# First expert layer of a graph network: PSUM banks handed out anew, result products over 128 partitions, no unread products

### What does this kernel compute?

```python
logits = xf @ router_w.T + router_b        # xf: 6250 x 256, normalised; 32 experts
idx = jnp.argmax(logits, axis=-1)          # one expert for each node
h = jax.nn.relu(jnp.einsum('nd,ndh->nh', xf, W1[idx]) + b1[idx])    # 64 hidden
out = jax.nn.relu(jnp.einsum('nh,nhd->nd', h, W2[idx]) + b2[idx])
x = x + out
```

### Which lines change?

PSUM banks 0 to 3 now hold the transposed rows of a turn's four tiles, banks 4 and 5 the hidden products in turn, and 6 and 7 the results in turn. The waits follow the banks: a hidden or a result product waits for the reader of the one two before it. The result product runs over 128 partitions instead of 64. For that, the upper 64 partitions of the hidden tile are set to zero once, and W2 is loaded a second time into its upper 64 partitions. The unread products are gone.

```diff
--- before.py
+++ after.py
@@ -1400,10 +1400,11 @@
         xn, xnT = space[:, 0:XN, :], space[:, XN:XN + 2, :]
         rw_n, rw = s.sb("router_natural", [E0, D]), s.sb("router", [P, DC, E0])
         rb = s.sb("router_bias", [P, E0])
-        w2 = s.sb("w2", [F0, E0, D])
+        x_bank, h_bank, y_bank = (lambda u: bank[u]), (lambda u: bank[4 + u % 2]), (lambda u: bank[6 + u % 2])
+        w2 = s.sb("w2", [P, E0, D])
         b1_n, b1, b2 = s.sb("b1_rows", [E0, F0]), s.sb("b1_T", [F0, E0]), s.sb("b2", [P, E0, D])
         x = b2[:, 0:AHEAD * CH, :].rearrange("p (n t) f -> p n t f", n=AHEAD)
-        hT = s.sb("hidden_T", [F0, 4, P])
+        hT = s.sb("hidden_T", [P, 4, P])
         router, loaded, loaded_b, rw_ps, rw_ok = (s.sem(n) for n in ("router_loaded", "weights_loaded", "biases_loaded", "router_in_psum", "router_ready"))
         x_in = [s.sem(f"x_loaded{u}") for u in range(AHEAD)]
         dve, mean_ok, node_ok, stat_ok, var_ok, sd_ok = (s.sem(n) for n in ("dve", "mean_ready", "x_ready", "stats_ready", "var_ready", "sd_ready"))
@@ -1411,7 +1412,7 @@
         written = [s.sem(f"xn_written{u}") for u in range(XN)]
         route_ok, w1_hi, w1_ok = s.sem("route_ready"), s.sem("w1_high"), s.sem("w1_split")
         tile_in = [s.sem(f"tile_loaded{u}") for u in range(8)]
-        out_ok = Landed(s, "y_written", 4)
+        out_ok, below_ok = Landed(s, "y_written", 4), s.sem("zeros_below")
         x_ps = Count(s, "x_in_psum", 8)
         x_hi, x_ok, h_ps, h_ok, y_ps, y_add, y_ok = (Count(s, n, 4) for n in (
             "xT_high", "xT_split", "hidden_T_in_psum", "hidden_T_ready", "y_in_psum", "y_biased", "y_ready"))
@@ -1424,6 +1425,8 @@
         @block.gpsimd
         def _(pool):
             route.pool()
+            nc.gpsimd.memset(hT[F0:P, :, :], 0.0).then_inc(below_ok, 1)
+            pool.wait_ge(below_ok, 1)
             for t in range(NT):
                 n, u = divmod(t, CH)
                 if u == 0:
@@ -1453,7 +1456,8 @@
                     sp.wait_ge(node_ok, (c + 1) * CH)
                     load_x(c + AHEAD)
                 if c == 2:
-                    sp.dma_start(w2[:, :, :], a["L0_ffn_W2"].rearrange("e h d -> h e d")).then_inc(loaded_b, 16)
+                    for r in range(0, P, F0):
+                        sp.dma_start(w2[r:r + F0, :, :], a["L0_ffn_W2"].rearrange("e h d -> h e d")).then_inc(loaded_b, 16)
                 for t in range(c * CH, (c + 1) * CH):
                     sp.wait_ge(xn_ok, t + 1)
                     sp.dma_start(k.xn0[(t + 1) * P:(t + 2) * P, :], xn[:, t % XN, :]).then_inc(written[t % XN], 16)
@@ -1497,14 +1501,14 @@
 
             def columns(t, u):
                 x_ps.done(act, t)
-                nc.scalar.activation(xT[0][:, u, :], bank[2 * u + 1][:, D:2 * D], ACT.Copy, scale=XS).then_inc(x_hi.sem, 1)
+                nc.scalar.activation(xT[0][:, u, :], x_bank(u)[:, 0:D], ACT.Copy, scale=XS).then_inc(x_hi.sem, 1)
             for u in range(4):
                 columns(u, u)
             with act.Fori(0, T // 4) as i:
                 e = registers(nc, mybir.EngineType.Activation, route.expert[0:1, bass.ds(i * 4, 4)], E0 - 1)
                 for u in range(4):
                     h_ps.done(act, i * 4 + u)
-                    nc.scalar.activation(hT[:, u, :], bank[2 * u][0:F0, 0:P], ACT.Relu, bias=col(b1, e[u]), scale=1.0 / (XS * WS)).then_inc(h_ok.sem, 1)
+                    nc.scalar.activation(hT[0:F0, u, :], h_bank(u)[0:F0, 0:P], ACT.Relu, bias=col(b1, e[u]), scale=1.0 / (XS * WS)).then_inc(h_ok.sem, 1)
                 for u in range(4):
                     columns(i * 4 + 4 + u, u)
                 for u in range(4):
@@ -1589,12 +1593,12 @@
             v.sem_inc(route_ok, 1)
             for n in (x_ok, y_add):
                 n.start(v)
-            v.wait_ge(loaded_b, 2 * 16)
+            v.wait_ge(loaded_b, 3 * 16)
             all_written(v)
 
             def column_rest(t, u):
                 x_hi.done(v, t)
-                nc.vector.scalar_tensor_tensor(xT[1][:, u, :], bank[2 * u + 1][:, D:2 * D], XS, xT[0][:, u, :], ALU.mult, ALU.subtract).then_inc(x_ok.sem, 1)
+                nc.vector.scalar_tensor_tensor(xT[1][:, u, :], x_bank(u)[:, 0:D], XS, xT[0][:, u, :], ALU.mult, ALU.subtract).then_inc(x_ok.sem, 1)
             for u in range(4):
                 column_rest(u, u)
             with v.Fori(0, T // 4) as i:
@@ -1604,7 +1608,7 @@
                 for u in range(4):
                     y_ps.done(v, i * 4 + u)
                     out_ok.slot(v, i, u)
-                    nc.vector.tensor_tensor(y[:, u, :], bank[2 * u + 1][:, 0:D], col(b2, e[u]), ALU.add).then_inc(y_add.sem, 1)
+                    nc.vector.tensor_tensor(y[:, u, :], y_bank(u)[:, 0:D], col(b2, e[u]), ALU.add).then_inc(y_add.sem, 1)
 
         @block.tensor
         def _(pe):
@@ -1641,7 +1645,8 @@
             route.slot_rows(pe)
             pe.wait_ge(route_ok, 1)
             pe.wait_ge(w1_ok, 1)
-            pe.wait_ge(loaded_b, 2 * 16)
+            pe.wait_ge(loaded_b, 3 * 16)
+            pe.wait_ge(below_ok, 1)
             passes = ((0, 0), (0, 1), (1, 0))
             for n in (x_ps, h_ps, y_ps):
                 n.start(pe)
@@ -1651,36 +1656,26 @@
                 u = slot % 4
                 pe.wait_ge(tile_in[slot], (i + 1) * 16)
                 for c in range(DC):
-                    last = nc.tensor.transpose(bank[2 * u + 1][:, D + c * P:D + (c + 1) * P], taken(slot)[:, c * P:(c + 1) * P], k.ident[:, :])
+                    last = nc.tensor.transpose(x_bank(u)[:, c * P:(c + 1) * P], taken(slot)[:, c * P:(c + 1) * P], k.ident[:, :])
                 last.then_inc(x_ps.sem, 1)
-
-            def unread(m):
-
-                for _ in range(m):
-                    nc.tensor.matmul(bank[0][:, P:2 * P], k.ident[:, :], k.ident[:, :], start=True, stop=True)
 
             def four(n, i, half):
 
                 e = registers(nc, mybir.EngineType.PE, route.expert[0:1, bass.ds(n, 4)], E0 - 1)
                 for u in range(4):
-                    h_ok.slot(pe, n + u)
-                    if u == 0:
-                        unread(2)
                     x_ok.done(pe, n + u)
+                    h_ok.slot(pe, n + u + 2)
                     for part, (pw, px) in enumerate(passes):
                         for c in range(DC):
-                            last = nc.tensor.matmul(bank[2 * u][0:F0, 0:P], col(w1[pw][:, c], e[u]), xT[px][:, u, c * P:(c + 1) * P],
+                            last = nc.tensor.matmul(h_bank(u)[0:F0, 0:P], col(w1[pw][:, c], e[u]), xT[px][:, u, c * P:(c + 1) * P],
                                                     start=(part == 0 and c == 0), stop=(part == 2 and c == DC - 1))
                     last.then_inc(h_ps.sem, 1)
                 for u in range(4):
-                    y_add.slot(pe, n + u)
                     turn(i + half, 4 * (1 - half) + u)
                 for u in range(4):
                     h_ok.done(pe, n + u)
-                    if u == 0:
-                        unread(4)
-                    x_ok.done(pe, n + 4 + u)
-                    nc.tensor.matmul(bank[2 * u + 1][:, 0:D], hT[:, u, :], col(w2, e[u]), start=True, stop=True).then_inc(y_ps.sem, 1)
+                    y_add.slot(pe, n + u + 2)
+                    nc.tensor.matmul(y_bank(u)[:, 0:D], hT[:, u, :], col(w2, e[u]), start=True, stop=True).then_inc(y_ps.sem, 1)
             for u in range(4):
                 turn(0, u)
             with pe.Fori(0, T // 8) as i:
```

### Where does the old version spend its time?

How to read it: one execution, slowest core, us unless ns; L and a number is a source line. 1 busy time by engine, 2 the same in 40 slices (tenths; PEclk the granted TensorE clock), 3 DMA queues, 4 the chain that set the end, 5 groups by cost and what they waited for, 6 DMA issues and landing times. The chain is left out here.

```text
span 3085.1 us, 49414 instructions
## 1 busy us (share of the span) xinstructions
PE 2053.0 (67%) x13355; PEld 1554.5 (50%) x13356; DVE 1801.3 (58%) x4427; ACT 1370.9 (44%) x3064; POOL 1556.5 (50%) x1492
## 2 busy tenths in 40 slices
PE   8999216565565565655556546955133599999998
PEld 5555104343343443443434535744133379999997
DVE  5422226566566566565666884455488785656565
ACT  4555225554454454554544123533134664444444
POOL 0066645666666666666661304544640145555554
PEclk9999557777787777777878557978555699999999
DMA  7577534444444444444441623566341152232231
GB/s 234 205 265 280 167 89 114 127 129 118 126 127 121 130 125 119 131 121 124 129 114 29 178 99 94 140 149 150 73 113 58 60 163 47 45 49 46 49 47 27
DMA packets 194691, 363.31 MB, mean 118 GB/s; under 512 B 52782, under 2 KB 127125, under 8 KB 187982
## 3 DMA queue, kind: packets, MB, share of 16 engines
q0 software_dynamic: 78160, 187.31, 25.6%
q1 hardware_dynamic: 106126, 171.10, 16.3%
q10 hardware_dynamic: 10240, 2.95, 0.4%
HBM read 246.22 MB, written 117.28 MB: 118 GB/s over the span
## 5 line engine op out<-in xcount | busy, mean ns | idle before, releaser
L834 POOL DMA_INDIRECT sum_ring<-h_tab,gnn_edge_row x880 | 833.9, 948 | 472.8 <-issue 245.0
L1107 PE MATMUL sum_bank<-sum_ring,sum_one_hot 128*128 128x264 f32 x1760 | 595.9, 482 | 232.8 <-DVE nodes_acc L971 152.3
L1107 PEld LDWEIGHTS sum_bank<-sum_ring,sum_one_hot 128*128 128x128 f32 x1760 | 385.0, 234 | 353.9 <-issue 288.6
L878 ACT ACTIVATE sum_one_hot_T<-sum_distance,sum_pick_unit 128x1024 f16<-128x1024 bf16 x110 | 126.3, 1148 | 620.0 <-remote 581.4
L2243 POOL DMA_INDIRECT out_dram<-moe_y,slots_nodes x112 | 193.4, 1726 | 262.8 <-ACT moe_y L2265 240.7
L964 DVE TENSOR_TENSOR sum_ring<-sum_ring,sum_bank 128x1024 f32<-128x1024 f32 x220 | 266.5, 1212 | 80.5 <-ACT sum_ring L906 79.5
L885 ACT ACTIVATE sum_distance_by_lane<-all_iota,gnn_minus_local 128x128 bf16<-128x128 f32 x880 | 267.4, 386 | 0.1
L2417 PE MATMUL moe_bank<-moe_w_high,slots_early 128*128 x896 | 245.8, 274 | 7.3 <-DVE moe_w_low L1745 7.3
L2417 PE MATMUL moe_bank<-moe_w_low,slots_early 128*128 x896 | 245.9, 274 | 0.0
L2417 PE MATMUL moe_bank<-moe_w_high,moe_hidden_low 128*128 x896 | 245.8, 274 | 0.0
L2234 POOL DMA_INDIRECT moe_tile<-normal,slots_rows x116 | 133.5, 1151 | 190.2 <-PEq L71 134.5
(11 more groups left out here) (451 smaller groups left out, 4661.6 us busy)
## 6 DMA issues: line engine op xcount, KB each, us to landing
h_tab<-rows_h_rows SPq DMA_DIRECT2D x49, 1056.0 KB
sum_local_rows<-local_tab SPq DMA_DIRECT2D x110, 256.0 KB
slots_stage<-in_L_ffn_W_dram SPq DMA_DIRECT2D x14, 1024.0 KB
sum_ring<-h_tab,gnn_edge_row POOLq DMA_INDIRECT x880
mask_tab<-rows_masks POOLq DMA_DIRECT2D x7, 1560.0 KB
sum_masks<-mask_tab SPq DMA_DIRECT2D x28, 390.0 KB
results<-moe_tiles SPq DMA_DIRECT2D x80, 128.0 KB
g_tab<-gnn_rows_out SPq DMA_DIRECT2D x49, 132.0 KB
```

Of the source, the lines that this page charges most:

```text
L834: nc.gpsimd.indirect_dma_start(ring[:, t % (RING * ST), :], None, k.h_tab, bass.IndirectOffsetOnAxis(k.edge_row[:, t:t + 1], 0)).then_inc( ...
L1107: last = nc.tensor.matmul(sum_b[j][:, 0:W0], hot[:, m % 3, t, :], ring[:, m % RING * ST + t, :], start=(u == 0), stop=(u == G - 1))
```

### What were the times without the change?

| | |
|---|---|
| time, median of 3 (lowest, highest) | 3087.48 us (3083.51, 3102.83) |
| the profiled execution's own time | 3086.86 us |
| its span | 3085.1 us |
| TensorE busy | 2053.0 us, 67% of the span |
| VectorE busy | 1801.3 us, 58% |
| ScalarE busy | 1370.9 us, 44% |
| GpSimd busy | 1556.5 us, 50% |
| hidden products of the first expert layer (L1672), first to last start | 1876.8 to 2022.9 us |

### What was predicted before the run?

The prediction took TensorE to bound the loop over the first expert layer's 80 tiles; 3087 - 13 (loop) + 10 (second W2 load) = 3084 us, between 3070 and 3118 us, with 0.84 chance of within 1%.

### What happened to the run time?

The kernel now needs 0.67% more time.

The changed kernel takes 3114.43 us (median of ten runs, 3104.57 to 3118.14), the kernel before, run beside it, 3092.62 us. The ratio is 1.0067, 95% interval 1.0052 to 1.0082: 0.67% or some 21 us slower.

The account below looks back on a forecast made before the run.

Parts of the forecast that it names:

- 13 us saved in the loop over the 80 tiles: First expert layer's loop, 20 turns of four tiles: a turn falls from 7.54 to 6.9 us, 20 x 0.64 saved.
- the second load of W2: On the queue writing normalised rows: 2.1 MB more at 212 GB/s, 10 us added, nearly all exposed.
- The unread products that were to pay for the load: TensorE products removed from each loop turn, 0.71 + 1.10 us; they partly fill waits, so not all comes back.
- of about 6.6 us of TensorE work in a turn, 4.75 remain: Loop turn without unread products: hidden products, transposes and result products remain, 4.75 us of TensorE work.
- The waits on two banks: In a loop turn, third hidden product waits for first ReLU, third result for first bias addition: 1.9 us, making about 6.65.
- the 7.54 of the one turn that was read: Loop turn before the change, from unread products at 1955.49 to those at 1963.03: 7.54 us, the saving's starting point.
- 0.25 us a turn: Loop allowance for some slow stretches at a lower granted clock, with TensorE about 70% busy; makes a turn 6.9 us.
- a clock of 0.70 throughout: Strongest way to a slower kernel: without filler 4.75 us become 6.8, a turn 8.7, the kernel 3121 us.
- 128 partitions for the result products: Result products in the loop over 128 rows: their 1.99 us a turn expected unchanged.

### Why was the prediction right and where it was wrong?

The prediction was 3084 us, no difference worth the name, with a range to 3118 us; the kernel took 3114.43 us and was 0.67% slower than before, by about 21 us. That lies within 1% and within the range, but on the other side of the sum: it set 13 us saved in the loop over the 80 tiles against 10 us for the second load of W2, and the loop lost time instead. Of the 21 us that load cost about 13; for most of the rest the hidden products in two banks instead of four account, as the kernel gained 6.5 us when they had four again (and the transposed rows two). The unread products that were to pay for the load were worth nothing.

**The main cause of the loss: the second load of W2 in the queue of the normalised rows.** This term was right. Ten microseconds were forecast, from two megabytes at 212 GB/s, on the ground that the eight buffers of normalised rows were used up by then. VectorE's wait on the row writes grew from 5.8 to 16.8 us, and with that load alone moved behind the last rows the wait fell to 5.9 us and the kernel from 0.67% to 0.24% slower than before. So 0.43 points of the 0.67, about 13 us, are the place of one DMA; the two ratios are known to about 0.15 and 0.2 points, so the 13 us are known to some 8, and the wait itself, 11 us longer, says the same. In the two profiled executions the loop weighs no less: it is 16 us longer. That the load is the larger part rests on the times of all runs.

**The term that failed: "of about 6.6 us of TensorE work in a turn, 4.75 remain".** The unread products were subtracted at full length. The windows of the two loops say otherwise (before, then changed: the stretch, its length, busy us of TensorE, its weight loads, VectorE, ScalarE and GpSimd, then granted clock, DMA share, GB/s):

```profile
1892.00:2022.00 130.00, 117.88 (x938) 94.13 (x936) 53.48 (x142) 67.03 (x213) 64.27 (x68) 0.99 0.58 139
```

```profile
1907.00:2050.00 143.00, 106.28 (x719) 76.95 (x718) 55.21 (x144) 76.47 (x216) 64.41 (x68) 0.93 0.52 128
```

Scaled to a turn (7.18 and 7.97 us, the means from one turn's first transpose to the next one's), TensorE's busy time went from 117.88 / 130 x 7.18 = 6.51 us to 106.28 / 143 x 7.97 = 5.92 us, 0.59 us less where 1.81 were taken out. So 5.92 us remained and not 4.75. By line of the kernel, hidden products went from 1.82 to 2.42 us a turn, result products from 1.98 to 2.36, transposes from 1.21 to 1.39. This came about in two ways. First, the remaining products spread out at full clock. The first two hidden products of a turn begin 0.36 us apart behind unread products in the kernel before, and 0.68 to 0.71 us apart in the changed kernel, with no bank to wait for; with the unread products put back the distance is 0.36 to 0.40 us. It need not be unread work: with four banks for results, when all the result products run in one go ahead of them, it is 0.36 us too, and with the unread products taken out of the kernel before, both distances occur. That the next instructions are lined up while the array works on something, whether read or not, is argued from these distances. The Trainium skill's page "TensorE: Matmul & The Clock Gate", section "Architectural detail: the array is 16× 32×32, not 1× 128×128", gives TensorE a queue of 64 instructions. The 0.36 us agree with such lining up; no run here shows the queue's length. Second, part of the loop ran at the lower clock: a turn's eight transposes took 1.97 us in every third turn or so, and 1.09 in the others. Taking the unread products out of the kernel before, and doing nothing else, shows the whole term to be empty: 0.16% faster, with an interval from 0.37% faster to 0.05% slower, where 20 times 1.81 us would have been 1.2%.

**The waits on two banks: right in kind and nearly in size, set against a wrong start.** The prediction had the third hidden product wait for the first ReLU and the third result for the first addition, 1.9 us a turn. Idle time was (143 - 106.28) / 143 x 7.97 = 2.05 us. But it had been only (130 - 117.88) / 130 x 7.18 = 0.67 us, and the mean turn before was 7.18 us and not the 7.54 of the one turn that was read. So idle time rose by 1.38 us, busy time fell by 0.59, and the turn grew by 0.79. That the banks have their part in it is shown by giving them back: with four banks for hidden products (and the transposed rows in two) the changed kernel's turn fell from 7.97 to 7.47 us, also at an unchanged clock of 1.00 (most turns from 7.73 to 7.77 us down to 7.16 to 7.45), and the kernel to 0.46% slower than before. With four for results alone it did not fall (8.08 us), as ScalarE's order then holds the hidden banks longer. What the two result banks cost by themselves stays open; with the hidden ones freed, TensorE's wait for the addition rose from 10.0 to 20.2 us in its loop. Four places within two banks were not tried: the Trainium skill's page "PSUM — Partial Sum Buffer", section "PSUM bank collisions raise a hardware error", says that two engines at one bank and the same 32 partitions at once raise an error. No run here shows that.

**The clock: rightly held to be a small term.** The prediction allowed 0.25 us a turn, and named a clock of 0.70 throughout as the strongest way to a slower kernel (its 24 us for that, 20 x (8.7 - 7.54), are 23). The changed loop was granted 0.93, and not evenly. Two of its turns, as windows:

```profile
1954.98:1962.72 7.74, 5.40 (x42) 3.87 (x41) 2.92 (x8) 4.16 (x12) 3.79 (x4) 1.00 0.49 149
1970.76:1978.99 8.23, 6.69 (x41) 5.03 (x40) 3.30 (x8) 4.57 (x12) 3.79 (x4) 0.84 0.39 120
```

Its turns at a clock of 1.00 took 7.73 to 7.77 us but for the last, so by estimate the clock made up 0.23 us of the mean of 7.97, and some 0.56 us over the 7.18 of before are there without it. Even at full clock TensorE is busy 5.40 us in such a turn and not 4.75. With the unread products back the loop was granted 0.98 and the turn took 8.62 us: what brought the clock back cost more than the clock.

**128 partitions for the result products: no cost seen, as forecast.** Four tiles' eight instructions took 1.99 us over 64 partitions, and 1.89 us over 128 at full clock, in the kernel with four banks for results, where they too run in one go. The 128 partitions were not run alone; the price that was seen is the load that fills the other half of W2.

### What carries over to other kernels?

Before work that "nobody reads" is counted as saved, look at how close the products behind it stand: here they began 0.36 us apart behind the filler and 0.70 us apart shortly behind a wait, and the filler had hidden that. When buffers go from four to two, follow the reader's own order to see when it frees them, and expect that freeing one pair hands part of its wait to the next. And a load that is not needed yet belongs behind the writes that are waited for, not ahead of them in their queue.

### What was not expected of the hardware?

Between two of the kernels the lower clock went with the shorter turn. The loop of the kernel before without its unread products was granted 0.82 and took 7.38 us a turn; the changed one was granted 0.93 and took 7.97, although within the changed one the turns at full clock were the shorter.

And the first two hidden products of a turn, six instructions of 128 columns each, began 0.36 us apart at full clock where TensorE had unread products or, with four banks for results, all result products in one go directly ahead, and 0.68 to 0.71 us apart in the changed kernel, where it had neither. So taking out products which nobody reads made those that count take longer.
